# Attention heads copied out of PSUM before, not after, a chunk's last rescaling and exponential

### What does this kernel compute?

```python
h = group_norm(x, norm_w, norm_b)
q, k, v = h @ Wq + bq, h @ Wk + bk, h @ Wv + bv          # per token
scores = einsum('bnc,bmc->bnm', q, k) * C ** (-0.5)      # 4096 x 4096 per image
attn = softmax(scores, axis=-1)
x = x + (einsum('bnm,bmc->bnc', attn, v) @ Wo + bo)
# layer 1, on tokens
t = t + windowed_linear_attention(layer_norm(t))
t = t + experts(layer_norm(t))                            # 8 experts, the best 2 weighed
```

### What was edited?

The call of `copy_heads` moves, in ScalarE's program alone, from behind the projections of the slot to ahead of `part_scales` and `exponentiate`. It stays behind `split_high`. The same instructions run with the same waits; the other engines' programs are as they were.

```diff
             for slot in range(END):
                 if slot - DELAY in SCORE_AT:
                     split_high(*SCORE_AT[slot - DELAY])
+                if slot in HEADS_AT:
+                    copy_heads(HEADS_AT[slot])
                 if slot in SCORE_AT:
                     n, i = SCORE_AT[slot]
                     if i % NG == NG - 1:
...
                     query_high(QUERY_AT[slot])
                 if slot in CENTRE_AT:
                     store_centred(CENTRE_AT[slot])
-                if slot in HEADS_AT:
-                    copy_heads(HEADS_AT[slot])
                 if slot in NORM_AT:
                     normalise(*NORM_AT[slot])
                 if slot in SIDE_AT:
```

### What does the profiler show before the change?

The page is one execution under the profiler, slowest core; times in us unless marked ns, Lnnn a source line. Parts: engine busy times, 40 slices in busy tenths (PEclk is TensorE's granted clock), DMA queues, the critical chain, the costliest instruction groups (busy, mean ns, idle before and its releaser), DMA issues.

```text
span 2150.7 us, 34945 instructions
## 1 busy us (share of the span) xinstructions
PE 2015.6 (94%) x11815; PEld 1283.7 (60%) x11903; DVE 1804.1 (84%) x3204; ACT 1599.2 (74%) x3122; POOL 586.7 (27%) x1704
## 2 busy tenths in 40 slices
PE   4888999999999999999999999999999999999976
PEld 1555566665666666665666666666566666666642
DVE  4887898898898888898888888989888888888834
ACT  3887787778777778878677887777777877788620
POOL 0011132332223332332222322232222233323332
PEclk9999999999999999999999999999999999999987
DMA  2798887776788777886677888886668887778800
GB/s 68 143 173 159 153 157 155 145 138 123 138 156 150 146 147 152 150 154 133 123 138 150 157 152 154 152 150 135 123 128 152 152 147 142 147 148 146 156 23 15
DMA packets 1083173, 297.47 MB, mean 138 GB/s; under 512 B 1068156, under 2 KB 1070684, under 8 KB 1082996
## 3 DMA queue, kind: packets, MB, share of 16 engines
q1 hardware_dynamic: 1081268, 294.78, 73.1%
q10 hardware_dynamic: 1728, 0.46, 0.1%
HBM read 18.35 MB, written 8.39 MB: 12 GB/s over the span
## 4 chain that ended last, share of the span: by engine, by line
PE 47%; DVE 21%; ACT 17%; issue 10%; POOL 5%; DMA 1%; ACTq 0%; DVEq 0%; POOLq 0%
PE psS L978 14%; DVE probs L724 9%; PE ps L1083 7%; ACT probs L463 7%; PE psO L996 5%; PE psO L997 5%; PE psO L998 5%; ACT split L474 4%; DVE split L734 4%; PE ps L1034 3%; PE ps L1024 2%; PE ps L1079 2%; ACT y L501 2%; POOL rsm L308 1%; DVE zg L832 1%
## 5 line engine op out<-in xcount | busy, mean ns | idle before, releaser
L463 ACT ACTIVATE probs<-psS,nb,sc 128x1024 f32<-128x1024 f32 x512 | 614.0, 1199 | 251.0 <-DVE probs L724 250.5
L734 DVE SCALAR_TENSOR_TENSOR split<-probs,weight,split 128x1024 f16<-128x1024 f32 x512 | 675.2, 1319 | 92.2 <-ACT split L474 86.3
L724 DVE TENSOR_SCALAR_CACHE_REDUCE probs<-psS,nsc 128x1024 bf16<-128x1024 f32 x512 | 655.1, 1280 | 101.3 <-PE psS L978 94.2
L474 ACT ACTIVATE split<-probs,weight 128x1024 f16<-128x1024 f32 x512 | 586.1, 1145 | 88.5 <-POOL weight L339 87.4
L996 PE MATMUL psO<-turned_p,vh 128*128 128x256 f16 x2048 | 559.5, 273 | 23.7 <-ACT zg L481 23.7
L997 PE MATMUL psO<-turned_p,vh 128*128 128x256 f16 x2048 | 559.2, 273 | 0.0
L998 PE MATMUL psO<-turned_p,vl 128*128 128x256 f16 x2048 | 559.0, 273 | 0.0
L978 PE MATMUL psS<-kh,qh 128*128 128x512 f16 x1024 | 305.7, 380 | 10.9 <-ACT probs L463 7.4
L978 PE MATMUL psS<-kh,ql 128*128 128x512 f16 x1024 | 305.5, 380 | 0.0
L978 PE MATMUL psS<-kl,qh 128*128 128x512 f16 x1024 | 305.5, 380 | 0.0
L1083 PE MATMUL ps<-zg,ew_s 128*128 128x512 f32 x512 | 268.1, 606 | 11.7 <-DVE zg L832 9.3
(11 more groups left out here) (175 smaller groups left out, 2333.0 us busy)
## 6 DMA issues: line engine op xcount, KB each, us to landing
h<-x_in SPq DMA_DIRECT2D x32, 256.0 KB, 3.8
turned_p<-split SPq DMA_TRANSPOSE x512, 4.3
tt<-x_in SPq DMA_DIRECT2D x32, 256.0 KB, 3.8
out<-ob SPq DMA_DIRECT2D x32, 256.0 KB, 3.0
ew_s<-expert_w SPq DMA_DIRECT2D x1, 512.0 KB
wkv_s<-l_wkvT SPq DMA_DIRECT2D x1, 128.0 KB
bkv_s<-l_bkv_rows SPq DMA_DIRECT2D x1, 128.0 KB
turned_p<-c_sel SPq DMA_DIRECT2D x1, 96.0 KB
```

The source lines that it names most:

```text
L463: nc.scalar.activation(probs[:, k % RP, :], bank("scores", k), ACT.Exp, scale=sc[:, :], bias=nb[:, t % 2, g:g + 1], accum_out=rowsum[:, t ...
L474: nc.scalar.activation(split[:, k % RH, 0, :], probs[:, k % RP, :], ACT.Copy, scale=weight[:, t % 2, g:g + 1]).then_inc(high_split, 1)
L724: v.tensor_scalar(probs[:, k % RP, 0:KG // 2].bitcast(bf16), bank("scores", k), nsc[:, :], None, ALU.mult, ALU.min, accum_out=nb[:, t % 2, ...
L734: v.scalar_tensor_tensor(split[:, k % RH, 1, :], probs[:, k % RP, :], weight[:, t % 2, g:g + 1], split[:, k % RH, 0, :], ALU.mult, ALU.sub ...
```

### How fast was the old version?

| what | value |
|---|---|
| median of 3 runs | 2152.53 us (2152.06 to 2152.56) |
| profiled execution, time | 2152.65 us |
| profiled execution, span | 2150.7 us |
| TensorE (PE) busy | 2015.6 us, 94% |
| VectorE (DVE) busy | 1804.1 us, 84% |
| ScalarE (ACT) busy | 1599.2 us, 74% |
| GpSimd (POOL) busy | 586.7 us, 27% |
| chain that ended last | PE 47%, DVE 21%, ACT 17%, issue 10%, POOL 5% |
| TensorE granted clock, mean | 0.988 of full speed |

### Faster or slower?

Run time went down by 0.96%.

The changed kernel takes 2131.75 us (median; 2130.34 to 2133.61) against 2152.45 us before: ratio 0.9904, 95% interval 0.989 to 0.9918. That is 20.7 us less.

A forecast was written before the change was run, and what follows sets the result against it. It took TensorE, the busiest engine, as standing still once per chunk for psO. 0.5 us for each of 28 chunks, 14 us, less 2 us at image starts, 13 us with more slack: 2139.5 us, range 2130 to 2148 us.

The forecast's parts named there:

- this wait (28 times, 23.7 us): First value product of each chunk waits until ScalarE has copied the last chunk's heads out of psO, 0.85 us each.
- the copy's 1.38 us of advance: In the chunk read, the copy moves from 1198.70 to 1197.32, more than nearly every wait; about 23 us of standing still go.
- the gate transposes behind the last value product: In the chunk read, they began at 1196.80, so psO was complete by 1197.32, when ScalarE turned to the rescaling.
- The size of the stall: In the chunk read, TensorE stood still 0.71 us before the value product began at 1199.52.
- What of it reaches the end: Not all 23 us arrive; 0.5 us counted for each of 28 chunks, 14 us.
- marked idle time of 0.45 us: ScalarE's only pause after the copy, at 1208.21 for VectorE's maximum; it and VectorE can be pulled forward about that much.
- longer waits of the expert products: The rest of the gain returns as TensorE's expert products waiting for VectorE, already 9.3 us in 17 waits.
- The price of the later exponential: Rescaling and exponential start later by the copy's length: no cost in steady chunks, 2 us in all at image starts.
- 2 us at the three image starts: In three chunks starting an image, the value projection takes the score bank right after, waiting up to 0.7 us longer.
- The predicted gain of 13 us: Whole kernel: 14 us less 2 us gives 12 us, and 13 us with more slack in some chunks.

### Why was the prediction right, and where its sizes were off?

A chunk's time is taken here from ScalarE's exponential of its tile 14 to that of the next chunk. Regular chunks are the 20 that lie neither around the start of an image nor at the ends of the kernel.

**The cause.** TensorE set the pace in the regular chunks, and stood still once per chunk because ScalarE did a rescaling and an exponential before it copied the heads out of psO, the one bank that the next chunk's first value product overwrites. With the copy ahead of both, it is over before TensorE asks: the value product starts 0.43 us after its scores and no longer 1.30 us after them. Regular chunks fell from 61.03 to 60.21 us, and the kernel from 2152.45 to 2131.75 us. That it is this stall and not ScalarE's new order as such is shown by a kernel that kept the new order but let TensorE wait for the exponential too: 2151.33 us, all of the gain gone. That psO's release set the time of a regular chunk, and not ScalarE's load, is shown in the old order by a second copy, which made it 0.78 us longer, and by an idle pass of ScalarE behind the copy, which cost it nothing (61.01 us).

**Direction and place: right.** The prediction named this wait (28 times, 23.7 us) and that the copy's 1.38 us of advance covers nearly all of it. Afterwards TensorE has no wait for the copy left. One row was read slightly late: the gate transposes behind the last value product began at 1196.69, and 1196.80 is the third of four. Nothing rests on the difference.

**The size of the stall: too small.** The prediction took the idle column, 0.71 us in the chunk it read. By the starts of the matmuls it was 0.87 us, since the recorded end of a matmul lies 0.16 us behind the time at which the next one can follow. Over 28 stalls that adds 28 x 0.16 = 4.5 us to the 23.7 us; the distances of starts add up to the same 28.2 us.

**What of it reaches the end: the term that was off most.** The prediction said that ScalarE could be pulled forward by its marked idle time of 0.45 us alone, counted 0.5 us for each of 28 chunks, and let the rest come back as longer waits of the expert products. Regular chunks gave 0.82 us of a stall of 0.87 us, and those waits stayed (9.3 and 9.1 us), so next to nothing came back. ScalarE's idle mark was not the ceiling. The work of ScalarE in that slot up to the exponential of tile 14 took 10.89 us before (1197.32 to 1208.21) and 10.12 us after (1186.81 to 1196.93): 0.77 us of room. A part of it has no idle mark. These are ScalarE's rows before the change, and then those after:

```profile
1204.21 1.20 ACT L463 ACTIVATE probs<-psS,nb,sc 128x1024 f32<-128x1024 f32 x1
...
1205.59 0.28 ACT L491 ACTIVATE xt<-ps 128x128 f32<-128x128 f32 x1
...
1206.61 1.16 ACT L474 ACTIVATE split<-probs,weight 128x1024 f16<-128x1024 f32 x1
```

```profile
1193.70 1.20 ACT L463 ACTIVATE probs<-psS,nb,sc 128x1024 f32<-128x1024 f32 x1
...
1194.89 0.27 ACT L491 ACTIVATE xt<-ps 128x128 f32<-128x128 f32 x1
...
1195.89 1.17 ACT L474 ACTIVATE split<-probs,weight 128x1024 f16<-128x1024 f32 x1
```

From the exponential to the token sums it was 1.38 us before and 1.19 us after, and from the high part (split) to the next exponential 1.60 us (1206.61 to 1208.21) and 1.04 us (1195.89 to 1196.93). That is 0.19 + 0.56 us, of which the column showed 0.45. This difference is how far ScalarE was pulled forward; it does not say by itself how much further it could have gone.

That there was room and that it is now spent was tried with an idle pass of ScalarE, 0.51 us long in its queue, behind the copy and the gates: in the old order it left regular chunks at 61.01 us (61.03 without it), in the new order it made them 0.49 us longer (60.70 against 60.21 us). There the later high part held up VectorE, which then waited for it 0.93 us and not 0.41 us, and TensorE spread the gates 0.49 us later behind its scores because VectorE's expert input was not ready. Doing the copy twice fits too: 0.78 us a chunk in the old order, through the wait for psO, and 0.81 us in the new one, through the wait for the gates. I had expected the second to be far cheaper and was wrong: psO had room in the new order, ScalarE had none.

**The price of the later exponential: right for regular chunks, too high elsewhere.** The prediction gave it no price in regular chunks and 2 us at the three image starts, where the value projection waits for the exponential's bank. With the gates' store moved ahead of it too, which made the exponential another 0.48 us later, regular chunks stayed at 60.20 us. At the image starts the wait of the value projection is there, as one new stall of 0.28 us in each. Before the change, the last wait of the projection at the second of these starts is the first row below. After it, the same wait is the first row of the second block, and behind it stands the new one:

```profile
1066.10 2.05 PE L962 MATMUL psS<-wvo_s,h 128*128 128x128 f32 x16 [1.04 <-ACT probs L463]
```

```profile
1056.53 2.05 PE L962 MATMUL psS<-wvo_s,h 128*128 128x128 f32 x16 [1.04 <-ACT probs L463]
...
1065.60 2.05 PE L962 MATMUL psS<-wvo_s,h 128*128 128x128 f32 x16 [0.28 <-ACT probs L463]
```

That is 0.8 us in the three, not 2. The chunks that start an image took 76.68 us after the change and 76.63 us before: the first two of them got 0.14 us shorter, the third 0.45 us longer, which stays unexplained. A further 0.48 us of delay cost 0.49 us each.

**A step that was missing: the chunks before an image's start.** There the stall was longer than in regular chunks, 1.22 to 1.42 us by the column, and the prediction counted these like the others. They went only from 65.19 to 65.12 us. The first row is that of the value product before the change; the second is the spreading of the gates in the same chunk after it.

```profile
999.72 0.28 PE L996 MATMUL psO<-turned_p,vh 128*128 128x256 f16 x1 [1.42 <-ACT zg L481]
```

```profile
991.58 0.38 PE L1079 MATMUL ps<-gT,sel 128*128 128x512 bf16 x1 [1.30 <-ACT gT L543]
```

TensorE passes the first door and stands at the next one, for the same engine: ScalarE normalises the next image in these slots and works with hardly a pause in both orders. From the high part ahead of the copy to the exponential of tile 14 it took 12.51 us before (996.49 to 1009.00) and 12.50 us after (986.94 to 999.44). Storing the gates earlier as well left these chunks at 65.10 us, and TensorE waited 0.94 us for VectorE. The idle pass made them about 0.5 us longer in both orders (65.69 and 65.64 us). So there ScalarE sets the pace, whatever TensorE is seen to wait for.

**The sum.** 20 regular chunks x 0.82 us = 16.4 us, 1.9 us in the first four chunks and 1.4 us in the last, nothing around the image starts: 19.7 us, from one profiled execution of each kernel. These two differ by 22.3 us, the medians by 20.7 us; the 1.9 us of the first four chunks can in part be TensorE's clock, which was 0.92 of full speed there (150 to 216 us) and 0.90 before. The predicted gain of 13 us was too small chiefly by 0.3 us in each regular chunk. I did not try to release psO in two halves, which would leave the exponential where it was. The Trainium skill, "PSUM — Partial Sum Buffer", section "Terms", says that two engines on the same bank and quadrant at once are a collision, and here TensorE writes one half of the bank while the other half is ready. No run here shows it.

### What carries over to other kernels?

Where a buffer exists once and the engine that sets the pace overwrites it, let its reader empty it as soon as it is full, ahead of work whose result is wanted later; look up for each piece of work who wants it and when. Read the length of a stall, and the room of the engines that must follow, from the distances of starts in a slot with a wait and one without, not from the idle column alone. The gain cannot be larger than the room of the engines that must follow; whether they have any left is seen from a pass of idle work put on one of them, in either order.

### What I had not expected of the hardware

A pair of TensorE's matmuls recorded as 0.59 us is followed by the next one 0.43 us after its start, so an idle time behind it reads 0.16 us too short. ScalarE shows the same on a smaller scale: the recorded 1.17 us of the high part (split) has the next exponential 1.04 us after its start, so the idle mark of 0.45 us stood for 0.56 us.
